# Relation layers of a graph network: gathers that wait for room in their buffer instead of for recent sums

### What is the reference?

```python
def _fast_rgcn_layer(x, src, tgt, edge_type, W_r, root_r, bias_r):
    N, d = x.shape
    R = W_r.shape[0]
    seg = tgt * R + edge_type
    msg = x[src]
    agg = jax.ops.segment_sum(msg, seg, num_segments=N * R).reshape(N, R, d)
    cnt = jax.ops.segment_sum(jnp.ones_like(edge_type, dtype=x.dtype), seg, num_segments=N * R).reshape(N, R, 1)
    agg = agg / jnp.clip(cnt, 1.0, None)
    out = jnp.einsum('nrd,rdo->no', agg, W_r)
    return out + x @ root_r + bias_r

h = jnp.maximum(_layernorm(x, axis=-1), 0.0)
for i in range(3):
    h = _fast_rgcn_layer(h, src, dst, edge_type_16, W[i], root[i], bias[i])
    if i < 2:
        h = jax.nn.relu(h)
x = x + h
```

### Which lines change?

For the gathers of pair n, the kernel before waits twice: ahead of the first tile until `gathered` of pair n-2 is summed, and ahead of the third tile until `filled` of pair n-2 is summed. The changed kernel waits once, ahead of the first tile, until `gathered` of pair n-8 is summed, the pair that used the same slot of `msg`. `MM0`, the start of the counter, goes from 4 to 16, so that this target is never below 1; all other waits on the counter hold `MM0` too. The wait for picked indices stays.

```diff
-MM0, EV0, AD0 = 4, 2, TURN
+MM0, EV0, AD0 = TURN, 2, TURN
...
             held(e, s_pk, ready, passed)
             for j in pairs:
                 summed = turn * TURN + (MM0 + l * NG + 2 * j)
+                held(e, s_mm, summed - 2 * TP + 1, passed)
                 for k in range(GT):
-                    if k == 0:
-                        held(e, s_mm, summed - 3, passed)
-                    elif k == 2:
-                        held(e, s_mm, summed - 2, passed)
                     e.indirect_dma_start(
                         out=t.msg[:, j, k].rearrange("p h f -> p (h f)"), out_offset=None,
```

### Where does the old version spend its time?

How to read it: one execution, slowest core, us unless ns; L and a number is a source line. 1 busy time by engine, 2 the same in 40 slices (tenths; PEclk the granted TensorE clock), 3 DMA queues, 4 the chain that set the end, 5 groups by cost and what they waited for, 6 DMA issues and landing times.

```text
span 3584.3 us, 81047 instructions
## 1 busy us (share of the span) xinstructions
PE 2763.9 (77%) x24551; PEld 1804.9 (50%) x24552; DVE 2235.3 (62%) x7930; ACT 1325.2 (37%) x2936; POOL 1221.6 (34%) x1269
## 2 busy tenths in 40 slices
PE   3346666666889997688888887888888878888887
PEld 1323333333555666455555555555555645555555
DVE  6688888887645346365565654655655555656655
ACT  0147777776322220333333333333333233333332
POOL 2020000000000000355555554555555445555554
PEclk9568888888999999899999998999999989999999
DMA  0010000001111002644444444444444444444442
GB/s 24 19 57 36 36 33 36 36 36 60 45 30 52 14 26 77 183 120 121 117 120 122 117 112 117 118 119 122 117 120 121 116 122 118 119 122 117 120 122 79
DMA packets 240378, 313.35 MB, mean 87 GB/s; under 512 B 41586, under 2 KB 213725, under 8 KB 240269
## 3 DMA queue, kind: packets, MB, share of 16 engines
q1 hardware_dynamic: 199596, 225.59, 23.4%
q0 software_dynamic: 40672, 86.39, 8.0%
HBM read 268.23 MB, written 43.59 MB: 87 GB/s over the span
## 4 chain that ended last, share of the span: by engine, by line
PE 29%; DMA 12%; issue 10%; DVE 3%; another core or an unknown queue 3%; POOL 2%; ACT 0%; DVEq 0%; SPq 0%; POOLq 0%; ACTq 0%
DMA arena<-pair,arena 11%; PE psum L2264 8%; PE psum L2277 8%; PE psum L2241 5%; PE psum L2288 5%; POOL arena L2181 2%; PE psum L2254 1%; DVE arena L2453 1%; DVE arena L2449 1%; DVE arena L2459 1%; PE psum L2215 1%; PE psum L2222 0%; DVE arena L2489 0%; DMA arena<-in_gbase 0%
## 5 line engine op out<-in xcount | busy, mean ns | idle before, releaser
L2181 POOL DMA_INDIRECT arena<-pair,arena x1212 | 1163.2, 960 | 960.2 <-DMA h<-h 509.5
L2459 DVE SCALAR_TENSOR_TENSOR arena<-psum,arena,work 128x304 f32<-128x304 f32 x606 | 427.3, 706 | 733.5 <-DMA h<-h 637.7
L2395 ACT ACTIVATE arena<-psum 128x512 f16<-128x512 f32 x303 | 180.8, 597 | 1185.2 <-remote 961.1
L2277 PE MATMUL psum<-arena 128*128 128x304 f16 x3939 | 564.9, 294 | 13.1 <-issue 12.0
L2241 PE MATMUL psum<-arena 128*32 128x256 f16 x7272 | 403.7, 278 | 218.2 <-issue 204.8
L2453 DVE TENSOR_SCALAR arena<-arena 128x304 f16<-128x304 f16 x2121 | 481.7, 298 | 0.0
L2264 PE MATMUL psum<-arena 128*128 128x304 f16 x2424 | 369.8, 295 | 115.5 <-DMA arena<-pair,arena 86.6
L2277 PEld LDWEIGHTS psum<-arena 128*128 128x128 f16 x3939 | 360.9, 98 | 190.2 <-issue 75.9
L2392 ACT ACTIVATE arena<-psum 128x1024 f16<-128x1024 f32 x303 | 309.0, 1020 | 204.8 <-DMA h<-h 121.7
L2241 PEld LDWEIGHTS psum<-arena 128*32 128x32 f16 x7272 | 167.3, 94 | 415.3 <-issue 393.3
L2288 PE MATMUL psum<-arena 128*128 128x152 f32 (+1 forms) x2496 | 373.2, 294 | 3.2 <-DVE arena L2459 2.1
(11 more groups left out here) (288 smaller groups left out, 3307.9 us busy)
## 6 DMA issues: line engine op xcount, KB each, us to landing
work<-inverse SPq DMA_DIRECT2D x606, 152.0 KB
arena<-pull SPq DMA_DIRECT2D x303, 224.0 KB
pull<-rows SPq DMA_DIRECT2D x101, 224.0 KB
arena<-pair,arena POOLq DMA_INDIRECT x1212
h<-work SPq DMA_DIRECT2D x8, 640.0 KB
h<-h POOLq DMA_DIRECT2D x8, 640.0 KB, 6.5
pair<-arena SPq DMA_DIRECT2D x12, 256.0 KB
x_pad<-arena SPq DMA_DIRECT2D x1, 1600.0 KB, 7.2
```

The lines of the kernel that those rows point to most:

```text
L2181: e.indirect_dma_start(out=t.msg[:, j, k].rearrange("p h f -> p (h f)"), out_offset=None, in_=d[f"pair_{l}"].rearrange("n h f -> n (h f)") ...
L2277: m = e.matmul(p.psum[:, 1, 0:KEYS], t.smsg[:, j % 2, tile, half, :], t.soh[:, j % 2, tile, :], start=(tile == 0 and half == 0), stop=(til ...
L2459: e.scalar_tensor_tensor(t.agg[h % 2][:, :, k % BATCH, :], p.psum[:, k % 2, 0:KEYS].rearrange("p (r w) -> p r w", r=REL), t.back[:, l:l + ...
```

### How fast was the old version?

| what | value |
|---|---|
| time, median of 3 runs | 3587.52 us (3582.74 to 3589.09) |
| profiled execution, time | 3586.09 us |
| profiled execution, span | 3584.3 us |
| busy: PE (matmul) | 2763.9 us, 77% |
| busy: DVE (VectorE) | 2235.3 us, 62% |
| busy: ACT (ScalarE) | 1325.2 us, 37% |
| busy: POOL (GpSimd) | 1221.6 us, 34% |
| DMA, mean over the span | 87 GB/s |
| granted TensorE clock, mean | 0.938 |

### What happened to the run time?

| | before | after |
|---|---|---|
| time, median | 3585.45 us (3582.74 to 3589.61) | 4479.82 us (4477.81 to 4487.92) |
| span of the profiled execution | 3584.3 us | 4480.6 us |
| granted TensorE clock, mean | 0.938 | 0.80 |

A forecast was written before the change was run, and what follows sets the result against it. The prediction took TensorE to set the pace in the relation layers, at 6.6 us a pair. From 3587.5 us it took 15 us for fewer waits and added 30 us for long bursts, about 3602; it predicted 3600 us, range 3515 to 3680.

The forecast's parts named there:

- the price of the long runs: Relation layers: bursts of 16 gathers without a pause were put at 0.1 us on each of 303 pairs, 30 us added.
- the sum of 3602 us: Whole kernel: 3587.5 us, less 15 us for fewer waits for gathered rows, plus 30 us for long bursts, about 3602 us.
- another chain: Relation layers: the next sum ends on something other than gathered rows, so only 15 us of TensorE's waits was counted.
- The chances: Whole kernel against the one before: 0.33 faster, 0.25 same, 0.42 slower.
- TensorE sets the pace.: Relation layers: a pair of edge groups takes 6.6 us, and TensorE's matmuls fill most of it.
- Little of the 97 us of waits for gathered rows counts.: Relation layers: TensorE waits at most 97 us for gathered rows; only 15 us was counted as gain.
- The other way that the prediction named: Relation layers: the 97 us of waits mostly go, given a lead of four pairs (26 us); gain 75 us, about 3512 us.
- If other engines or transfers advance better in the pauses.: Relation layers: losing GpSimd's pause after every fourth gather costs some of that progress, put at 30 us over 303 pairs.

The follow-up runs named there:

- run 13: Not a label of a run: the text says that after the run of 16 gathers, 13 matmuls take 3.25 us instead of 1.85.

### Why was the prediction wrong?

**The main cause.** The prediction was 3600 us, with a range of 3515 to 3680; measured were 4479.82 us. Waiting for recent sums had broken GpSimd's gathers into runs of four (5.0 us) with pauses of about 1.9 us. Without those waits the gathers come in runs of 16, about 20 us long, and in such a run TensorE goes slow: VectorE's mean of one sum began 20.0 us after the sum's first matmul was recorded, where it begins 1.89 us after it between runs. The other engines wait for TensorE. That took the relation layers' main stretch from 2095 to 2980 us, and the kernel from 3585.45 to 4479.82 us. With the new, looser wait left in place and a pause of about 1.5 us put after every four gathers, the kernel took 1.2% more than before instead of 25%; with runs of eight it took 14.9% more. That orders the loss by the length of the run: 1.012, 1.149 and 1.250 of the time before, for 4, 8 and 16 gathers; the pauses differed too (1.5 us after four, about 2.4 us after eight), so it is an order and not a law. Where GpSimd paused after every four until their rows had landed, 2.5 to 3.0 us, the kernel took 6.3% more than before: GpSimd then needed 7.2 us and more for a pair, and TensorE waited 261 us for its rows.

**The step that failed: the price of the long runs.** The prediction saw that the pauses would go and that 16 gathers would come in a row, and put 0.1 us a pair on it, 30 us. Measured, it is (4479.82 - 3585.45) / 303 = 2.95 us a pair, thirty times as much, and this term alone makes nearly the whole of what the sum of 3602 us lacks. The cost was taken to be a small contention whose size no row gave, when a bound could have been had from the profile before. It shows these lines, two while gathers run and two after the last of them, which began at 3555.16 us (L2264 is a pair's first sum, L2277 its second, L2459 VectorE's mean):

```profile
2205.16 1.21 PE L2264 MATMUL psum<-arena 128*128 128x304 f16 x8
...
2209.86 1.37 DVE L2459 SCALAR_TENSOR_TENSOR arena<-psum,arena,work 128x304 f32<-128x304 f32 x2 [2.82 <-PE psum L2277]
```

```profile
3561.76 1.84 PE L2277 MATMUL psum<-arena 128*128 128x304 f16 x13 [0.82 <-DVE arena L2459]
...
3563.63 0.74 DVE L2459 SCALAR_TENSOR_TENSOR arena<-psum,arena,work 128x304 f32<-128x304 f32 x1 [1.39 <-PE psum L2277]
```

While gathers ran, the first of the two means at 2209.86 us began 3.5 us after the recorded end of its sum (2206.37 us), with VectorE idle for 2.82 us of them; with no gathers left a mean began at once (3563.60 and 3563.63 us). The prediction noticed that everybody went on about 1.1 us after a run of four had ended, and laid it to "another chain". By the runs since, it was the sign that the gathers held TensorE up until a run had ended. A run of 16 lasts 15 us longer than a run of four (20 and 5.0 us), and four pairs share that: up to 3.75 us a pair, 1136 us in all, as an estimate. The measured 2.95 us lie below that bound.

**The chances.** Slower had the largest chance, 0.42, and slower it was, but that is no credit to the mechanism: no term of the sum led beyond 3680 us.

**"TensorE sets the pace."** Right in the main, but the 6.6 us of a pair were not all its matmuls' own: between runs of gathers of the changed kernel a pair takes 5.2 us. By this comparison some 1.4 us of the 6.6 were already the gathers' doing, the waits for gathered rows (97 us over 303 pairs, 0.3 us) among them.

**"Little of the 97 us of waits for gathered rows counts."** Not contradicted, but not shown by itself. The changed kernel has none of these waits and is slower; with the loose wait and a pause of 1.5 us after every four gathers TensorE waited 5.6 us for gathered rows, and the kernel still took 1.2% more than before. That pause is shorter than the 1.9 us before, so a gain may have been eaten up by it. The other way that the prediction named, 3512 us by a gain of 75 us, did not come about in any run that gathers all rows.

**"If other engines or transfers advance better in the pauses."** An engine did, TensorE; transfers are not the cause. In the middle of a slow stretch only the gathers themselves moved data (52 GB/s, 18.8% of the DMA engines). With gathered rows cut to a quarter of their bytes the kernel took 4478.99 us, the same as with whole rows.

**Not the lead, not the waits as such.** With runs of four and the long lead kept, the loss was 1.2%. With a wait for the rows of the pair ahead at each pair but the first of a turn, which ends at once (9.1 us in all) and so leaves the runs whole, the kernel took 4478.7 us.

**Gathers, not GpSimd's being busy.** With three gathers of each four replaced by writes of about 0.9 us to a scratch area (three quarters of the gathered sums left out), GpSimd was busy for 60% of the relation layers' main stretch, against 55% before the change, and stood only 0.95 us between its bursts of 4.0 us; the kernel took 3345.32 us, 7% less than before. Other work of GpSimd without any break, as long as a run of 16 gathers, was not run.

**The clock follows.** In the changed kernel's trace it is 1.00 when TensorE becomes slow (about 3007 us) and 0.50 (1.2 GHz) from 3010 us on; after the run 13 matmuls take 3.25 us instead of 1.85 until it rises again. It adds to the loss: TensorE's busy time grew by 338 us (1729.25 to 2067.41), which is, as an estimate, the most that the clock can have of the 885 us by which the main stretch grew.

**What stays open** is how the gathers hold up TensorE: whether by GpSimd's part in a gather or by the DMA engines' part. The number of rows of a gather was not varied. With all rows gathered, no pause shorter than 1.47 us and no runs shorter than four were tried.

### What carries over to other kernels?

Gathers that GpSimd issues can hold up TensorE although it waits for none of their rows, so a loose wait that lets them run far ahead isn't free: count how many come in a row, and break the row (here a pause of 1.5 us after four took back 24 of the 25 per cent). Where consumers start late although the sum they wait for is recorded as done, TensorE is behind its records; look for what the other engines did in that time, and compare with a stretch of the same trace where they do nothing. A term that rests on no row should be bounded before it is given a small number: find what such a lag goes along with, and take it to last as long as the change lets that last.

### What did the runs show of the hardware?

TensorE's records can lead its work by about 60 instructions: in the changed kernel, from the recorded end of a sum at 3006.71 us to its mean at 3024.86 us, 31 matmuls and 31 weight loads were recorded. The Trainium skill, "TensorE: Matmul & The Clock Gate", section "Architectural detail: the array is 16× 32×32, not 1× 128×128", gives TensorE's queue as 64 deep; the trace agrees, with 62.

TensorE was held up by gathers whose rows it did not wait for: the mean of a sum whose matmuls were recorded within 1.85 us began 20.0 us after the first of them. The Trainium skill, "SBUF — State Buffer", section "SBUF: two separate sides", says that PE (TensorE) never waits on anyone at the engine side of SBUF, the on-chip memory. One could take from that that gathers cost TensorE nothing, and the measured 20.0 us decide against it; they don't show at which place TensorE was held, so they don't contradict the sentence itself.

GpSimd's plain writes do hold up VectorE. In the run where writes of 900 integers a partition stood for three of each four gathers, four one-hots took 2.89 us beside such writes and 0.92 us otherwise, and VectorE's busy time was 2671.2 us, against 2235.3 us before the change. The 1.97 us more are near the two writes of 0.90 and 0.88 us that began meanwhile (2612.82 and 2613.88 us). The same section of the same page of the Trainium skill tells of a port pair that VectorE and GpSimd lock against each other for a whole instruction; the trace agrees.
